# A fused hypergraph block: the first and the last group of all five engines reordered

## What was changed

The first iteration and what stands ahead of it are reordered on all engines. The incidence of the second group is turned, summed and squared in the bank of `ps_y` instead of `ps_adj`. `at_sb` gets two buffers. Loads of `adj` are issued four groups ahead instead of three, and the order of the first loads changes. The first weights are turned in two halves with other products between them, the second weights between the hidden blocks. The sums of the first four groups read the edge weights where they lie, without a copy. The spread of the first group's inverse degrees goes to `sq_all` in another layout. The last iteration gets an order of its own on GpSimd, ScalarE, VectorE and TensorE. The last group's `mix` takes one full float32 product of `at_sb` and `v_sb` in place of three products of high and low parts. The remaining lines of the diff, among them the same replacement of `ps_adj` by `adj_bank(k, off)` in other helpers, are left out here.

```diff
-        at_sb = sb("at_sb", [P, G4, P])
+        at_sb = sb("at_sb", [P, 2, G4, P])
...
+        def adj_bank(k, off):
+
+            return ps_y if isinstance(k, int) and grp(k, off) == 1 else ps_adj
...
+            load_adj(0, 1)
             sp.dma_start(w2_rows[:, :, :], w2.rearrange("(b p) h -> p b h", p=P)).then_inc(w2_in, 16)
-            load_adj(0, 1)
-            for row, values, arrived in ((gamma_all, gamma, gamma_in), (beta_all, beta, beta_in),
-                                         (b2_all, b2, b2_in)):
+            for row, values, arrived in ((gamma_all, gamma, gamma_in), (b2_all, b2, b2_in),
+                                         (beta_all, beta, beta_in)):
                 sp.dma_start(row[:, :], values.partition_broadcast(P)).then_inc(arrived, 16)
+            load_adj(0, 2)
             load_x(0, 1)
-            load_adj(0, 2)
+            load_adj(0, 3)
...
-                if exists(k, off + 3):
-                    load_adj(k, off + 3)
+                if exists(k, off + 4):
+                    load_adj(k, off + 4)
...
-            edge_columns(0, 0)
-            edge_columns(0, 1)
             weigh_edges(0, 0)
...
-            low_at(0, 0)
             weigh_edges(0, 1)
-            edge_columns(0, 2)
...
+                weigh_edges(k, off + 2)
+                low_at(k, off)
                 low_at(k, off + 1)
-                weigh_edges(k, off + 2)
-                edge_columns(k, off + 3)
+
+            def last_iteration(k, off):
+                h_scale(k, off - 1, (0, 1))
+                residual(k, off, 0)
+                low_v(k, off - 1, 0)
+                add_pair(k, off, 0)
+                add_pair(k, off, 1)
+                add_squares(k, off)
+                z_scale(k, off - 1, (0, 1))
+                residual(k, off, 1)
...
-            for db in range(DB):
-                nc.scalar.activation(w1_hi[:, db], ps_v[:, db], ACT.Copy).then_inc(w1_hi_ready, 1)
+            nc.scalar.activation(w1_hi[:, 0], ps_v[:, 0], ACT.Copy).then_inc(w1_hi_ready, 1)
             act.wait_ge(d_spread, 1)
-            nc.scalar.activation(d_inv_all[:, 0].rearrange("p (i j) -> p j i", j=G4),
-                                 ps_hid[1][:, :].rearrange("p (j i) -> p j i", i=P), ACT.Copy).then_inc(d_copied, 1)
-            act.wait_ge(b2_in, 16)
-            for a in range(2):
-                nc.scalar.activation(b2_half[:, a], b2_all[:, :], ACT.Copy, scale=0.5).then_inc(b2_ready, 1)
-            at_high(0, 0)
+            nc.scalar.activation(sq_all[:, :], ps_hid[1][:, :], ACT.Copy).then_inc(d_copied, 1)
+            act.wait_ge(w1_turned, 2)
+            nc.scalar.activation(w1_hi[:, 1], ps_v[:, 1], ACT.Copy).then_inc(w1_hi_ready, 1)
             u_high(0, 0)
+            copy_inc_t_bf(0, 1)
+            copy_inc_t(0, 1)
             act.wait_ge(b1_ready, 1)
 
             def first_iteration(k, off):
                 h_block(k, off, 0)
-                copy_inc_t_bf(k, off + 1)
-                copy_inc_t(k, off + 1)
+                act.wait_ge(b2_in, 16)
+                for a in range(2):
+                    nc.scalar.activation(b2_half[:, a], b2_all[:, :], ACT.Copy, scale=0.5).then_inc(b2_ready, 1)
                 h_block(k, off, 1)
                 act.wait_ge(w2_turned, 1)
                 for i in range(2):
                     nc.scalar.activation(w2_hi[:, 2 * i:2 * i + 2, 0:d_in], ps_v[:, 2 + i], ACT.Copy
                                          ).then_inc(w2_hi_ready, 1)
                 h_high(k, off, 0)
+                copy_inc_t_bf(k, off + 2)
                 h_block(k, off, 2)
+                copy_inc_t(k, off + 2)
                 h_block(k, off, 3)
                 h_high(k, off, 1)
                 square(k, off, 0)
                 square(k, off, 1)
-                copy_inc_t_bf(k, off + 2)
-                copy_inc_t(k, off + 2)
-                at_high(k, off + 1)
+                at_high(k, off)
                 u_high(k, off + 1)
                 copy_inc_t_bf(k, off + 3)
                 copy_inc_t(k, off + 3)
+                at_high(k, off + 1)
...
+            def last_iteration(k, off):
+                h_block(k, off, 0)
+                h_block(k, off, 1)
+                v_high(k, off - 1, 0)
+                h_high(k, off, 0)
+                v_high(k, off - 1, 1)
+                h_block(k, off, 2)
+                square(k, off, 0)
+                h_block(k, off, 3)
+                h_high(k, off, 1)
+                square(k, off, 1)
+                normalise(k, off - 1)
...
-            v_high(PAIRS - 1, 1, 0)
-            v_high(PAIRS - 1, 1, 1)
...
+                wait(dve, u_done, DB * (g - 1))
+                wait(dve, at_hi_ready, g - 1)
+                wait(dve, at_lo_ready, g - 1)
...
             inverses(0, 0)
-            incidence(0, 1)
-            dve.wait_ge(w1_hi_ready, DB)
...
+            dve.wait_ge(w1_hi_ready, 1)
+            nc.vector.tensor_tensor(w1_lo[:, 0], ps_v[:, 0], w1_hi[:, 0].bitcast(F32), ALU.subtract
+                                    ).then_inc(w1_lo_ready, 1)
             scale_at(0, 0)
+            dve.wait_ge(w1_hi_ready, 2)
+            nc.vector.tensor_tensor(w1_lo[:, 1], ps_v[:, 1], w1_hi[:, 1].bitcast(F32), ALU.subtract
+                                    ).then_inc(w1_lo_ready, 1)
             dve.wait_ge(b1_turned, 1)
             nc.vector.tensor_copy(b1_col[:, :], ps_y[:, 0:HB]).then_inc(b1_ready, 1)
+            incidence(0, 1)
...
             def first_iteration(k, off):
                 inverses(k, off + 1)
+                incidence(k, off + 2)
                 dve.wait_ge(w2_hi_ready, 2)
...
                 h_low(k, off, 0)
-                incidence(k, off + 2)
                 h_low(k, off, 1)
+                inverses(k, off + 2)
+                scale_at(k, off + 1)
+                incidence(k, off + 3)
                 beta_sums()
-                scale_at(k, off + 1)
-                keep_t()
                 u_low(k, off + 1, 0)
                 u_low(k, off + 1, 1)
-                inverses(k, off + 2)
-                incidence(k, off + 3)
+                keep_t()
                 sum_squares(k, off)
+
+            def low_v_half(k, off):
+                n = 2 * grp(k, off) + 1
+                dve.wait_ge(v_hi_ready, n + 1)
+                dve.wait_ge(y_done, 2 * n - 2)
+                nc.vector.tensor_tensor(v_lo[:, 2:4], v_sb[:, 2:4], v_hi[:, 2:4].bitcast(F32), ALU.subtract
+                                        ).then_inc(v_lo_half_ready, 1)
+
+            def last_iteration(k, off):
+                h_variance(k, off - 1, (0, 1))
+                v_rows(k, off - 1, 0)
+                v_rows(k, off - 1, 1)
+                low_v_half(k, off - 1)
+                h_low(k, off, 0)
+                z_rows(k, off - 1, 0)
+                h_low(k, off, 1)
+                z_rows(k, off - 1, 1)
+                z_moments(k, off - 1, 0)
+                z_moments(k, off - 1, 1)
+                z_variances(k, off - 1, 0)
+                z_variances(k, off - 1, 1)
+                sum_squares(k, off)
+                h_variance(k, off, (0,))
+                z_shifts(k, off - 1)
...
-            h_variance(PAIRS - 1, 1, (0,))
             v_rows(PAIRS - 1, 1, 0)
-            low_v_last(0)
             h_variance(PAIRS - 1, 1, (1,))
+            z_rows(PAIRS - 1, 1, 0)
             v_rows(PAIRS - 1, 1, 1)
-            low_v_last(1)
-            z_rows(PAIRS - 1, 1, 0)
             z_moments(PAIRS - 1, 1, 0)
...
+                g, bank = grp(k, off), adj_bank(k, off)
                 wait(pe, inc_t_ready, g + 1)
-                wait(pe, group_w_ready, g + 1)
                 wait(pe, q_summed, g - 2)
+                if isinstance(k, int) and g < 4:
+                    pe.wait_ge(edge_split, 6)
+                    weights = edge_parts[:, 3 * G4 * g:3 * G4 * (g + 1)]
+                else:
+                    wait(pe, group_w_ready, g - 3)
+                    weights = group_w[:, :]
...
+                        if isinstance(k, int) and g == GROUPS - 2 and q == 1:
+                            pe.wait_ge(v_lo_half_ready, 1)
...
+            def mix_last(b):
+
+                g, q = GROUPS - 1, b // 2
+                if b % 2 == 0:
+                    pe.wait_ge(v_ready, G4 * g + 2 * q + 2)
+                    pe.wait_ge(z_ready, 2 * g + q)
+                nc.tensor.matmul(ps_y[:, (b % 2) * d_in:(b % 2 + 1) * d_in], at_sb[:, g % 2, b], v_sb[:, b],
+                                 start=True, stop=True).then_inc(y_done, 1)
...
-            pe.wait_ge(w1_in, 16)
...
-            sums(0, 0)
+            stay_warm(8)
             pe.wait_ge(b1_in, 16)
             nc.tensor.transpose(ps_y[:, 0:HB], b1_rows[:, :], ident[0:HB, 0:HB]).then_inc(b1_turned, 1)
-            stay_warm(8)
+            sums(0, 0)
+            pe.wait_ge(w1_in, 16)
+            turn_w1(0)
             pe.wait_ge(d_inv_ready, 1)
...
             last.then_inc(d_spread, 1)
```

(126 more changed lines are left out.)

8 lines of the change are left out of this document (2 added, 6 removed).

## The computation

```python
def hypergraph_conv(x, adj, W, b):
    N, C, _ = adj.shape
    H = (adj != 0).astype(x.dtype)
    w = adj.reshape(N, -1)[:, :C]
    xw = jnp.einsum('ncd,hd->nch', x, W)
    Dn = jnp.einsum('nce,ne->nc', H, w)
    Dn = jnp.where(Dn > 0, 1.0 / Dn, 0.0)
    Be = H.sum(axis=1)
    Be = jnp.where(Be > 0, 1.0 / Be, 0.0)
    m = Be[:, :, None] * jnp.einsum('nce,nch->neh', H, xw)
    out = Dn[:, :, None] * jnp.einsum('nce,neh->nch', H, m)
    return out + b

h = jax.nn.relu(hypergraph_conv(x, adj, W1, b1))      # 256 -> 512
h = layer_norm(h, gamma, beta)
y = hypergraph_conv(h, adj, W2, b2)                   # 512 -> 256
x = _layernorm(x + (y + x), axis=-1)
```

## The kernel as it stood

| what | value |
|---|---|
| median of 3 runs | 584.35 us (583.81 to 585.54) |
| the profiled execution, its own time | 585.45 us |
| span of its profile | 583.6 us |
| TensorE matmul busy | 553.1 us, 95% |
| TensorE weight load busy | 504.8 us, 87% |
| GpSimd busy | 495.3 us, 85% |
| VectorE busy | 459.7 us, 79% |
| ScalarE busy | 391.6 us, 67% |
| mean granted clock of TensorE | 0.981 of full speed |
| TensorE's share of the chain that ended last | 87% |

### One profiled run, no edit

The page is one execution under the profiler, slowest core; times in us unless marked ns, Lnnn a source line. Parts: engine busy times, 40 slices in busy tenths (PEclk is TensorE's granted clock), DMA queues, the critical chain, the costliest instruction groups (busy, mean ns, idle before and its releaser), DMA issues.

```text
span 583.6 us, 13353 instructions
## 1 busy us (share of the span) xinstructions
PE 553.1 (95%) x4030; PEld 504.8 (87%) x4030; DVE 459.7 (79%) x987; ACT 391.6 (67%) x613; POOL 495.3 (85%) x435
## 2 busy tenths in 40 slices
PE   7687999999999999999999999999999999999982
PEld 6576899999999999999999999999999999999961
DVE  3535888888888888888888888888888888887765
ACT  3443767867676678676766786767667867676661
POOL 3433999999999999999999999999999999998881
PEclk9969999999999999999999999999999999999995
DMA  7103233323232433232323332323233422332012
GB/s 247 37 0 77 72 108 110 108 72 90 90 108 72 108 108 108 70 92 93 105 72 108 108 108 70 92 91 107 72 108 108 108 72 89 93 89 68 26 36 72
DMA packets 61032, 52.11 MB, mean 89 GB/s; under 512 B 6612, under 2 KB 56536, under 8 KB 61016
## 3 DMA queue, kind: packets, MB, share of 16 engines
q1 hardware_dynamic: 61016, 51.92, 30.7%
HBM read 35.06 MB, written 16.84 MB: 89 GB/s over the span
## 4 chain that ended last, share of the span: by engine, by line
PE 87%; issue 3%; POOL 3%; DMA 2%; DVE 2%; ACT 1%; SPq 0%; POOLq 0%; DVEq 0%; ACTq 0%
PE hid L858 30%; PE ps_v L892 29%; PE hid L839 10%; PE ps_y L907 7%; PE ps_adj L829 4%; PE ps_adj L872 3%; PE ps_adj L805 1%; DMA adj_sb<-in_adj 1%; DMA w_rows<-in_L_gnn_W 1%; POOL v_lo L343 1%; POOL sq_pair L359 1%; POOL sq_all L366 1%; POOL xb_sb L322 1%; PE ps_adj L815 1%; PE ps_adj L817 1%
## 5 line engine op out<-in xcount | busy, mean ns | idle before, releaser
L892 PE MATMUL ps_v<-w_hi,h_hi 128*128 128x258 f32 x512 | 142.1, 299 | 1.2 <-ACT h_hi L453 1.2
L892 PE MATMUL ps_v<-w_lo,h_hi 128*128 128x256 f32 x512 | 133.9, 283 | 0.0
L496 ACT ACTIVATE out_sb<-z_sb,z_shift,z_rstd 128x256 f32<-128x256 f32 x124 | 64.5, 590 | 103.4 <-DVE z_shift L673 103.4
L359 POOL TENSOR_TENSOR sq_pair<-h_sq 128x512 f32<-128x512 f32 x64 | 110.4, 1744 | 8.7 <-ACT h_sq L458 8.4
L613 DVE TENSOR_TENSOR h_lo<-h_sb,h_hi 128x1024 fp32r<-128x1024 f32 x64 | 110.8, 1732 | 8.4 <-ACT h_hi L453 6.5
L343 POOL TENSOR_TENSOR v_lo<-v_sb,v_hi 128x512 fp32r<-128x512 f32 x62 | 108.8, 1776 | 4.3 <-ACT v_hi L482 4.3
L858 PE MATMUL hid<-u_hi,w_hi 128*128 128x512 f32 x256 | 107.4, 420 | 0.9 <-ACT u_hi L489 0.6
L892 PE MATMUL ps_v<-w_hi,h_lo 128*128 128x258 f32 x512 | 106.3, 289 | 1.1 <-DVE h_lo L613 1.1
L858 PE MATMUL hid<-u_hi,w_lo 128*128 128x512 f32 x256 | 101.3, 396 | 0.0
L445 ACT ACTIVATE h_sb<-hid,b_col 128x512 f32<-128x512 f32 x128 | 84.8, 680 | 22.9 <-PE hid L858 22.9
L892 PEld LDWEIGHTS ps_v<-w_hi,h_hi 128*128 128x128 f32 x512 | 98.2, 192 | 1.8 <-ACT h_hi L453 1.7
(11 more groups left out here) (100 smaller groups left out, 1082.1 us busy)
## 6 DMA issues: line engine op xcount, KB each, us to landing
x_sb<-in_x SPq DMA_DIRECT2D x32, 512.0 KB, 3.6
out<-out_sb SPq DMA_DIRECT2D x31, 512.0 KB, 3.1
adj_sb<-in_adj SPq DMA_DIRECT2D x32, 256.0 KB, 3.8
d_inv_all<-d_inv_rows SPq DMA_DIRECT2D x31, 256.0 KB, 3.4
w_rows<-in_L_gnn_W SPq DMA_DIRECT2D x2, 512.0 KB, 6.2
out<-out_sb SPq DMA_DIRECT2D x2, 256.0 KB, 2.1
d_inv_rows<-d_inv SPq DMA_DIRECT2D x31, 2.0 KB, 3.2
gamma_all<-in_L_gnn_gamma SPq DMA_DIRECT2D x1, 256.0 KB, 7.2
```

Source lines behind the costliest of these rows:

```text
L359: nc.gpsimd.tensor_tensor(sq_pair[:, i], h_sq[:, 2 * i], h_sq[:, 2 * i + 1], ALU.add).then_inc(pair_ready, 1)
L496: nc.scalar.activation(out_sb[:, p, b], z_sb[:, b], ACT.Identity, scale=z_rstd[:, b:b + 1], bias=z_shift[:, b:b + 1]).then_inc(out_ready, 1)
L892: last = nc.tensor.matmul(ps_v[:, b, 0:n], h[:, hb, nodes_b], w[:, hb, 0:n], start=(piece == 0 and i == 0), stop=(piece == 2 and i == 1))
```

## A guess before measuring

TensorE was taken to set the pace, with gains only at both ends: 584.35 us less 9 (holes, clock, smaller waits), 3 (early start) and 3.5 (tail) gives 568.9; about 2 us of new waits makes 571 us, range 565.5 to 577.5.

## Timing with the edit

The edit saved 2.9% of the run time.

| | before | after |
|---|---|---|
| median of 4 runs | 584.08 us | 567.2 us |
| lowest to highest | 583.18 to 585.54 | 566.58 to 567.55 |
| span of the profiled execution | 583.6 us | 565.0 us |
| mean granted clock | 0.981 | 0.995 |

The kernel is faster by 16.9 us: ratio 0.9708, 95% interval 0.9685 to 0.973. The spans differ by 18.6 us, a little more than the medians, because the profiled execution of before was at the upper end of its runs (585.45 us).

A forecast was written before the change was run, and what follows sets the result against it.

The forecast's parts named there:

- The clock term: First group: after TensorE's holes the granted clock is 0.70 over 15 us, costing some 4.5 us; 3 us counted as gain.
- The smaller waits: First group, TensorE: waits smaller than the two holes go, counted as 2 us of gain.
- the two holes of 1.82 and 2.62 us: First group: TensorE's waits for the second and third groups' turned incidence both go, 4 us of gain.
- The early start: Head: sums and inverse degrees ahead of the first weights' turn start the first mixing near 12.5 instead of 15.5, 3 us.
- New waits: Between the reordered engines (second group's squares, GpSimd's backlog of low parts): they should keep about 2 us of the gain.
- The end: Tail: float32 products and earlier squares gain 3.5 us; a lower clock there would keep a part.
- the detour of rounding and subtraction: Last mixing: about 1.3 us per half goes with float32 products, while the products themselves cost about the same.
- The microsecond from the squares: Tail: the earlier squares let the first half of the last mixing start about a microsecond earlier.
- The strongest way to end slower: Head's clock low for longer, tail's float32 products at that clock, a displaced load delaying the third group: 588 us; slower 0.03.

## Looking back

### Why the prediction was right, and where it missed

It forecast faster, 571 us in a range of 565.5 to 577.5; measured 567.2 us. The direction and the range held; the gain was 16.9 us where 13 were forecast.

**The cause.** With only the new head the kernel took 570.35 us, 14.2 us less than before; with only the new end 581.93 us, 2.6 us less. The main cause is that TensorE's holes in the first group go, and with them the fall of its clock. From the first mixing to the turn of the first squares the traces show 33.6 us before and 22.8 us after. Of these 10.7 us the clock is 4.0 us: with identity products put into the holes of the kernel before, and no wait removed, the granted clock stayed at 1.00 from 10 to 60 us and the stretch took 29.55 us. The other 6.7 us are left by subtraction, and TensorE's waits of over 0.5 us in the stretch fell by 6.1 us, from 9.2 to 3.1.

**The clock term was right in kind and counted 1 us low.** The prediction put the low clock at some 4.5 us from a window at 0.70 over 15 us, and then counted 3 us of it; measured 4.0 us. The Trainium skill (TensorE: Matmul & The Clock Gate, Part 1: The HAM clock gate) says that the gate has two states, half rate and full, and that activity releases it. The trace agrees: the granted clock was 0.50 in one window of the kernel with only the new end and 1.00 in all windows from 10 to 60 us of the kernel with the filled holes, with the same dependences.

**The smaller waits were sized too small.** The prediction counted 4 us for the two holes of 1.82 and 2.62 us; 0.60 us is left of them, so 3.8 us came. It counted 2 us for smaller waits; three of 0.91, 1.10 and 1.67 us went, 3.7 us. Putting a hole of 2.81 us back in place of the 0.60 us cost the changed kernel 2.7 us, wait and clock together.

**The early start was smaller than sized.** The first mixing was expected 3 us earlier, near 12.5; it came at 13.15, 2.35 us earlier by the two traces. A part of this is run to run: with the old order ahead of the first iteration it started between 14.42 and 15.50 us in four traces, with the new one between 12.77 and 13.46 us in four, so the means lie 1.8 us apart.

**New waits came, and were outweighed.** The prediction let new waits between the reordered engines keep 2 us, and named the squares of the second group. One such wait came: TensorE stands 1.44 us for the second group's `at_sb`. Rows of VectorE and GpSimd ahead of it, from the trace of after:

```profile
26.80 2.63 POOL L365 TENSOR_TENSOR sq_pair<-h_sq 128x512 f32<-128x512 f32 x2 [3.75 <-ACT h_sq L472]
27.15 1.05 DVE L611 TENSOR_SCALAR safe<-sums 128x8 f32<-128x8 f32 x1
28.47 0.97 DVE L616 SCALAR_TENSOR_TENSOR d_inv<-sums,inv 128x4 f32<-128x4 f32 x1
29.36 1.05 DVE L631 TENSOR_TENSOR at_sb<-ps_y,d_inv_all 128x512 f32<-128x512 f32 x1
```

Before, `safe` and `d_inv` of this group took 0.17 and 0.16 us. The 1.7 us that they lose beside GpSimd's additions are more than the whole wait. This is argued from the rows; no run moved the additions. In the kernel with one hole put back both stand 3 us later, the two operations take 1.05 and 0.95 us beside the same additions, and the wait is 1.43 us.

**A gain was not forecast at all, and this is the step that failed.** Behind the first group the prediction expected only new waits, and had no term for a gain. In the second group VectorE had waited 3.30 us for a load of `adj`, and `v_sb` and `v_lo` behind it; with the new head the wait is gone and that group takes 2.2 us less, 17.02 against 19.26 us. Four traces with the old order of loads show that wait at 2.36 to 3.30 us and the group at 18.4 to 19.3 us, also when the filled holes kept the clock at full. Four traces with the load issued earlier show no such wait and 16.9 to 17.0 us, also when one hole and the low clock were put back. So neither the holes nor the clock explain it. What is left is the load, issued at 21.31 instead of 48.86 us; that it is the cause is argued from these traces, as no run changed the loads alone. The wait stood in the trace before, in the same timeline as the holes.

**The end: total held, its division not.** The prediction took 3.5 us; the traces give 3.3 us, from the `h_rstd` of the last but one group to the end. It put the detour of rounding and subtraction at 1.3 us per half, the products themselves at about the same, and 1 us on turning the squares earlier. With three rounded products put back in the new order the kernel took 569.66 us, 2.5 us more, and its end 30.25 us, as long as with the old order. So the float32 product carries the whole: two detours of 1.3 us, and products that were not the same but shorter, 1.13 us in the second half where the rounded ones took 1.94 us with the granted clock at 0.50 to 0.57. The microsecond from the squares did not come. They turn 11.94 us after the `h_rstd` of the group before, which is 0.56 us earlier than before, but the last group's first `v_sb` starts 15.71 us after it, where it was 15.44 us. The timeline of after shows why:

```profile
551.25 1.30 POOL L328 TENSOR_TENSOR xb_sb<-x_sb,b_half 128x512 f32<-128x512 f32 x1
551.31 0.15 DVE L656 TENSOR_SCALAR h_mean<-ps_v 128x2 f32<-128x2 f32 x1
551.49 1.07 DVE L659 SCALAR_TENSOR_TENSOR mean_sq<-h_mean 128x2 f32<-128x2 f32 x1
```

The same operation on two columns took 0.16 us before. Here it ends at 552.56 us, with GpSimd's residual at 552.55, which the new order puts in its way. The 0.9 us lost there are more than the 0.56 us that the squares had gained. That the overlap is the cause is argued from the rows; no run moved the residual.

**The strongest way to end slower** was a clock kept low for longer at both ends, at 588 us. It didn't occur: the new head holds the full clock, and the float32 products took 1.13 us in either half. In the kernel with only the new end the second half did run at the low clock, 2.08 us, and that kernel gained 2.6 us all the same.

### What to carry to other kernels

A hole in TensorE's work can be paid twice, once as the wait and once as the half-rate stretch behind it, here with 6.1 and 4.0 us; size it as both, and test the second part alone by putting idle products into the hole. In this pipeline the gains at the two ends added up, 14.2 and 2.6 us of 16.9 us, so each could be read and tried by itself. Besides "new waits", look for a DMA wait on a helper engine just behind the stretch that is moved: it may go as well. When GpSimd's work is moved, see which of VectorE's small operations it then lies beside.

### What the runs showed of the hardware

The clock fell while no single wait of TensorE in the first group was longer than 2.81 us. In the trace before it fell after waits of 1.82 and 2.62 us, came back (a product of 256 columns took 0.28 us at 33.76 us), and fell again after waits of 0.91, 0.51 and 1.10 us (0.41 us at 38.49 us). In the changed kernel with one hole put back it fell after 2.81 us. With the two larger holes filled it still fell, to 0.69 from 35 to 40 us, after three waits of 1.16, 0.51 and 1.09 us within four microseconds. In the changed kernel itself the longest wait of the first group is 1.44 us, a wait of 0.51 us stands 3.4 us ahead of it, and the clock held. The moment of the fall differs between executions of the same instructions: the window from 20 to 25 us had 1.00 in the kernel before and 0.66 in the kernel with only the new end, whose heads are alike; there the clock was 1.00 from 25 to 30 us and 0.97 from 30 to 35 us, around and behind a wait of 2.61 us.

Some of VectorE's small operations on SBUF last until a GpSimd operation beside them ends. `mean_sq` took 0.16 us alone and 1.07 us beside a residual addition; making an incidence took 0.43 us alone and 1.25 us beside `edge_inc` and the copy of `group_w` behind it (from 45.99 us, against 45.93 us, in the trace before); `safe` took 0.17 us alone and 1.05 us beside `sq_pair`. `h_mean`, which reads a PSUM bank, took 0.15 us in the middle of the residual. The Trainium skill (SBUF — State Buffer, SBUF: two separate sides) says that VectorE and GpSimd take a shared pair of ports by an exclusive lock that is held for the whole instruction, when VectorE's operation runs in a two-port mode, or has two SBUF inputs while GpSimd's reads SBUF; these rows agree with it. One overlap does not: `d_inv`, with two SBUF inputs, took 0.16 us at 52.04 us in the trace before, beside GpSimd's `h_rstd` (51.41 to 52.43 us).
